# Row-tile runs shared by tokenizer squares and attention stages, with packed rests and a shorter rounding scale

## The edit

Tokenizer squares are split into full matmuls, half-row matmuls and the third chunk. W2, L, F1, F2 and F3 are issued inside the run of an attention stage, so that the half-row matmuls of both come together; F2 also joins its half-column matmuls with those of the key layer. The second image's result moves from the first PSUM bank to the second, and its readouts on ScalarE become two. The rests (last 64 channels) of query's and value's first layer are packed into one pair of units: four matmuls in place of six, and the order of the units is now key, query, value. The key offsets are computed in the bank of the key's second layer and read out by ScalarE in place of VectorE. The hidden rounding scale takes four steps a tile in place of five, with three more small operations once a pair (in the last two pairs three times a pair). The lists of all engines are laid anew; the drain has other extra matmuls in other places.

```diff
+                    mm(out_A(img), w[:, AA, :], chunks[img], start=True, stop=False, skip_group_check=True)
+
+            def square_rows(i, chunks, after):
+
+                w = w_sq[:, i]
+                for img in range(2):
+                    done = mm(out_A(img), w[HALF[img], B0A + img, :], chunks[2][HALF[img], :], start=False, stop=True,
+                              skip_group_check=True)
                 done.then_inc(after, 1)
-                mm(dstB, w[:, AB0, :], chunks[0], start=True, stop=False)
-                mm(dstB, w[:, AB1, :], chunks[1], start=False, stop=False)
-                mm(dstB, w[:, BB, :], chunks[2], start=False, stop=True).then_inc(after, 1)
-
-            def pointwise(i, srcA, srcB, full):
-                square(i, [srcA[0], srcA[1], srcB], [img_cols(pA, 0), img_cols(pA, 1)], pB[:, 0:N_PATCH],
-                       N_PATCH, full)
+
+            def square_columns(i, chunks):
+
+                w = w_sq[:, i]
+                for c in range(2):
+                    mm(out_B[HALF[c], :], w[:, AB0 + c, HALF[c]], chunks[c], start=False, stop=False,
+                       skip_group_check=True)
+
+            def square_rest(i, chunks, after, columns):
+
+                w = w_sq[:, i]
+                if not columns:
+                    for c in range(2):
+                        mm(out_B, w[:, AB0 + c, :], chunks[c], start=False, stop=False, skip_group_check=True)
+                mm(out_B, w[:, BB, :], chunks[2], start=False, stop=True, skip_group_check=True).then_inc(after, 1)
 
             def acc_chunks(layer):
                 s = ACC[layer]
-                return ([accA[s][:, 1 + img * IMG1:1 + img * IMG1 + N_PATCH] for img in range(2)],
-                        accB[s][:, 1:1 + N_PATCH])
+                return [*(accA[s][:, 1 + img * IMG1:1 + img * IMG1 + N_PATCH] for img in range(2)),
+                        accB[s][:, 1:1 + N_PATCH]]
 
...
 
-            def mlp_wide(a, name, u0, src):
+            def wide_full(a, name, u0, src):
 
                 w = w_sq[:, SQUARES.index(name)]
                 dst = [unit_bank(a, u0 + c)[:, 0:T] for c in range(2)]
                 for c in range(2):
                     unit_free(a, u0 + c)
-                    if u0 == U_Q1 and c == 0:
+                    if u0 == U_K1 and c == 0:
                         took(a, U_XT + 2)
-                    if u0 == U_K2 and c == 0 and first(a):
+                    mm(dst[c], w[:, AA, :], src[:, c, :], start=True, stop=False)
+
+            def wide_rows(a, name, u0, src):
+
+                w = w_sq[:, SQUARES.index(name)]
+                for c in range(2):
+                    mm(unit_bank(a, u0 + c)[:, 0:T], w[HALF[c], B0A + c, :], src[HALF[c], 2, :], start=False,
+                       stop=True).then_inc(at_full, 1)
+
+            def mlp_wide(a, name, u0, src):
+                wide_full(a, name, u0, src)
+                wide_rows(a, name, u0, src)
+
+            def rest_query_value(a):
+
+                w = w_sq[:, SQUARES.index("qw1")]
+                dst = [unit_bank(a, U_QV + c)[:, 0:T] for c in range(2)]
+                for c in range(2):
+                    unit_free(a, U_QV + c)
+                    if c == 0 and first(a):
                         pe.wait_ge(s_qkw, QK_STEPS)
-                    mm(dst[c], w[:, AA, :], src[:, c, :], start=True, stop=False)
+                    mm(dst[c], w[:, AB0 + c, :], xT[:, c, :], start=True, stop=False)
                 for c in range(2):
-                    mm(dst[c], w[HALF[c], B0A + c, :], src[HALF[c], 2, :], start=False, stop=True).then_inc(at_full, 1)
-
-            def mlp_half(a, name, u0, src):
+                    mm(dst[c], w[HALF[c], BB, :], xT[HALF[c], 2, :], start=False, stop=True).then_inc(at_full, 1)
+
+            def half_columns(a, name, u0, src):
 
                 w = w_sq[:, SQUARES.index(name)]
-                dst = unit_bank(a, u0 + 2)[:, 0:T]
                 unit_free(a, u0 + 2)
                 for c in range(2):
-                    mm(dst[HALF[c]], w[:, AB0 + c, HALF[c]], src[:, c, :], start=True, stop=False)
-                mm(dst, w[:, BB, :], src[:, 2, :], start=False, stop=True).then_inc(at_full, 1)
+                    mm(unit_bank(a, u0 + 2)[HALF[c], 0:T], w[:, AB0 + c, HALF[c]], src[:, c, :], start=True, stop=False)
+
+            def half_rest(a, name, u0, src):
+
+                w = w_sq[:, SQUARES.index(name)]
+                mm(unit_bank(a, u0 + 2)[:, 0:T], w[:, BB, :], src[:, 2, :], start=False, stop=True).then_inc(at_full, 1)
+
+            def offset_columns(a):
+
+                b = unit_bank(a, U_K2 + 2)
+                for t in range(2):
+                    for of, w in ((2, c_qk[:, 0:2]), (0, c_qk[:, 2:3]), (1, c_qk[:, 2:3])):
+                        at = R_AT + 2 * t + of % 2
+                        for h in range(2):
+                            lo = t * P + h * DB
+                            mm(b[HALF[h], at:at + (2 if of == 2 else 1)], hk[:, of, lo:lo + DB], w, start=False,
+                               stop=of == 1, skip_group_check=True)
+
+            def offset_rest(a):
+
+                r = unit_bank(a, U_K2 + 2)[0:ROWS[2], R_AT + 4:R_AT + 6]
+                mm(r, hk[:, 2, tok_cols(2)], c_qk[:, 0:2], start=False, stop=False, skip_group_check=True)
+                for img in range(2):
+                    mm(r[:, img:img + 1], hk[:, img, tok_cols(2)], c_qk[:, 2:3], start=False, stop=img == 1,
+                       skip_group_check=True)
+
+            def mlp_half(a, name, u0, src):
+                half_columns(a, name, u0, src)
+                if name == 'kw2':
+                    offset_columns(a)
+                    offset_rest(a)
+                half_rest(a, name, u0, src)
 
...
-                    pe.wait_ge(r_added, a)
-                layer_ready(a, L_)
-                pointwise(SQUARES.index("pl_pw"), *acc_chunks(L_), e_pw)
-
-            def layer_F1(b):
-                if not first(b):
-                    pe.wait_ge(z_step, (b - 1) * 4 + 1)
-                layer_ready(b, F1_)
-                pointwise(SQUARES.index("f1_pw"), *acc_chunks(F1_), h_pw)
-
-            def layer_F2(b):
-                if not last(b):
-                    pe.wait_ge(glob_saved, b + 2)
-                layer_ready(b, F2_)
-                pointwise(SQUARES.index("f2_pw"), *acc_chunks(F2_), h_pw)
+            def operands(s):
+
+                if s == W2_:
+                    return SQUARES.index("pg_w2"), [img_cols(g2A, 0), img_cols(g2A, 1), g2B[:, :]], e_pw
+                name = {G_: "pg_pw", L_: "pl_pw", F1_: "f1_pw", F2_: "f2_pw"}[s]
...
+                    pe.wait_ge(g_act, pair + 2)
+                if s != W2_:
+                    layer_ready(pair, s)
+
+            def layer(pair, s):
+                i, chunks, after = operands(s)
+                square_ready(pair, s)
+                square_full(i, chunks)
+                square_rows(i, chunks, after)
+                square_rest(i, chunks, after, False)
+
+            def wide_layer(a, name, u0, src, pair, s):
+                i, chunks, after = operands(s)
+                wide_full(a, name, u0, src)
+                square_ready(pair, s)
+                square_full(i, chunks)
+                wide_rows(a, name, u0, src)
+                square_rows(i, chunks, after)
+                square_rest(i, chunks, after, False)
+
+            def whole_layer(a, name, u0, src, pair, s):
+                i, chunks, after = operands(s)
+                wide_full(a, name, u0, src)
+                square_ready(pair, s)
+                square_full(i, chunks)
+                wide_rows(a, name, u0, src)
+                square_rows(i, chunks, after)
+                square_columns(i, chunks)
+                half_columns(a, name, u0, src)
+                square_rest(i, chunks, after, True)
+                half_rest(a, name, u0, src)
+
+            def scores_layer(a, pair, s):
+                i, chunks, after = operands(s)
+                scores_full(a)
+                square_ready(pair, s)
+                square_full(i, chunks)
+                scores_rows(a)
+                square_rows(i, chunks, after)
+                square_rest(i, chunks, after, False)
+
+            def wide_F3(a, name, u0, src, b):
+                wide_full(a, name, u0, src)
+                F3_full(b)
+                wide_rows(a, name, u0, src)
+                F3_rows(b)
 
             def layer_F3(b):
+                F3_full(b)
+                F3_rows(b)
+
+            def F3_full(b):
                 if not last(b):
...
-                    rounded_token_transposes(it - 6, 1)
-                if on[2]:
-                    embed_chunk(it - 2, EMB_LA, range(4, 6))
-                if on[6]:
-                    ffn_in(it - 6, 1)
-                if on[5]:
-                    scores(it - 5)
-                if on[6]:
-                    rounded_hidden_transposes(it - 6, 0)
...
+            def rest_out(a, c):
```

(150 more changed lines are left out.)

2311 lines of the change are left out of this document (1084 added, 1227 removed).

## The program it belongs to

```python
loc = conv(x, pl_w, pl_b, stride=16)
loc = dwconv(gelu(loc), pl_dw, pl_pw, pl_pwb)             # L
g = gelu(conv(wavelet_packet(x), pg_w1, pg_b1))
g = gelu(dwconv(g, pg_dw, pg_pw, pg_pwb))                 # G
glob = conv(g, pg_w2, pg_b2)                              # W2
h = (1.0 - gate) * loc + gate * glob
h = relu(dwconv(h, f1_dw, f1_pw, f1_pwb))                 # F1
h = relu(dwconv(h, f2_dw, f2_pw, f2_pwb))                 # F2
h = dwconv(loc + h, f3_dw, f3_pw, f3_pwb)                 # F3
h = concat([cls, layernorm(tokens(h))], txt)              # 325 tokens of 192
# attention on layernorm(h)
q, k, v = (gelu(x @ w1 + b1) @ w2 + b2 for each of the three)
y = ((q @ k.T / scale) * (0 <= i - j < 64)) @ v
h = h + layernorm(y)
# feed-forward on layernorm(h)
bitlinear(x, w, g): x_n = rmsnorm(x, g); s = 127 / max(max|x_n|, 1e-5)
                    return (clip(round(x_n * s), -128, 127) / s) @ ternary(w).T
up, gate = split(bitlinear(x, w_in, g_in))                # 192 -> 2 x 512
h = h + bitlinear(silu(gate) * up, w_out, g_out)          # 512 -> 192
```

## Baseline

| | |
|---|---|
| median of 3 | 1091.65 us (1091.4 to 1092.73) |
| profiled execution, its span | 1093.53 us, 1091.7 us |
| TensorE (PE) busy | 1023.6 us, 94% |
| VectorE (DVE) busy | 980.1 us, 90% |
| ScalarE (ACT) busy | 871.5 us, 80% |
| GpSimd (POOL) busy | 786.5 us, 72% |
| chain that ended last | PE 72%, DVE 18%, ACT 5%, issue 3%, POOL 1% |

### One profiled run, no edit

One profiled execution on the slowest core, in us unless ns is written; L12 is line 12 of the kernel. 1 busy time (PEld: TensorE's weight loads), 2 busy tenths in 40 slices (PEclk: granted clock), 3 DMA queues, 4 the chain that ended last, 5 costly groups with the idle time before them and its releaser, 6 DMA issues.

```text
span 1091.7 us, 19103 instructions
## 1 busy us (share of the span) xinstructions
PE 1023.6 (94%) x5644; PEld 707.4 (65%) x5694; DVE 980.1 (90%) x2859; ACT 871.5 (80%) x2167; POOL 786.5 (72%) x919
## 2 busy tenths in 40 slices
PE   5897999999999999999999999999999999898965
PEld 4664676666768576767667685767676676554622
DVE  1879778999999999999999999999999999888796
ACT  3637758797989899898979898998989787966645
POOL 3337567778788888878787888888787868774444
PEclk9979999999999999999999999999999999999998
DMA  9111000101001010101010010101010000000000
GB/s 359 53 45 44 8 31 19 51 5 59 15 21 53 21 53 21 53 12 58 5 62 12 21 53 21 53 21 53 12 59 5 24 9 18 12 17 12 22 13 23
DMA packets 23686, 41.14 MB, mean 38 GB/s; under 512 B 3648, under 2 KB 20384, under 8 KB 21280
## 3 DMA queue, kind: packets, MB, share of 16 engines
q1 hardware_dynamic: 23584, 39.93, 10.8%
HBM read 31.02 MB, written 7.99 MB: 36 GB/s over the span
## 4 chain that ended last, share of the span: by engine, by line
PE 72%; DVE 18%; ACT 5%; issue 3%; POOL 1%; DMA 0%; SPq 0%; DVEq 0%; ACTq 0%; POOLq 0%
PE bank L575 15%; PE bank L607 5%; PE bank L724 5%; PE bank L553 5%; PE bank L554 4%; DVE bank L2279 4%; PE bank L609 3%; PE bank L618 3%; PE bank L617 3%; PE bank L666 2%; PE bank L557 2%; PE bank L558 2%; PE bank L556 2%; PE bank L734 2%; PE bank L744 2%
## 5 line engine op out<-in xcount | busy, mean ns | idle before, releaser
L2279 DVE SCALAR_TENSOR_TENSOR bank<-padA,c_col,bank 128x406 f32<-128x406 f32 x560 | 358.5, 640 | 9.1
L575 PE MATMUL bank<-x_sb,w_emb 128*128 128x392 f32 x576 | 219.5, 510 | 3.9 <-ACT padB L1242 1.8
L1301 ACT ACTIVATE prod<-padB,c_col 128x196 f32<-128x196 f32 x432 | 176.5, 449 | 5.2 <-DVE padB L2291 2.6
L575 PEld LDWEIGHTS bank<-x_sb,w_emb 128*128 128x128 f32 x576 | 101.2, 193 | 61.0 <-issue 10.2
L1301 ACT ACTIVATE early<-padB,c_col 128x196 f32<-128x196 f32 x288 | 123.0, 449 | 15.4 <-POOL accB L3588 15.3
L3554 POOL TENSOR_TENSOR yg<-y_f,c_gout 128x512 f32<-128x512 f32 (+2 forms) x73 | 92.8, 1271 | 25.3 <-DVE y_f L2562 22.9
L553 PE MATMUL bank<-accA,w_sq 128*128 128x196 f32 x256 | 66.5, 341 | 8.6 <-DVE accA L2279 4.8
L724 PE MATMUL bank<-w_in,xq 128*128 128x512 bf16 (+2 forms) x253 | 68.3, 387 | 6.1 <-ACT xq L1367 4.2
L1373 ACT ACTIVATE th<-bank,sm 128x512 f32<-128x512 f32 (+2 forms) x73 | 49.8, 683 | 23.9 <-PE bank L724 23.8
L2269 DVE TENSOR_SCALAR bank<-padA,c_col 128x406 f32<-128x406 f32 x80 | 51.0, 638 | 19.3 <-ACT padA L1249 16.0
L3570 POOL TENSOR_TENSOR prod<-prod 128x392 f32<-128x392 f32 x48 | 48.9, 1019 | 25.8 <-ACT prod L1301 25.8
(11 more groups left out here) (320 smaller groups left out, 3021.4 us busy)
## 6 DMA issues: line engine op xcount, KB each, us to landing
x_sb<-xt SPq DMA_DIRECT2D x16, 1176.0 KB, 5.2
out<-o_sb SPq DMA_DIRECT2D x64, 96.0 KB, 1.8
w_sq<-squares SPq DMA_DIRECT2D x1, 3840.0 KB, 15.6
h_sb<-txt SPq DMA_DIRECT2D x32, 51.8 KB
out<-o_sb SPq DMA_DIRECT2D x32, 48.0 KB, 2.0
h_sb<-txt SPq DMA_DIRECT2D x32, 44.2 KB
w_in<-win SPq DMA_DIRECT2D x1, 1024.0 KB, 17.6
h<-h SPq DMA_DIRECT2D x16, 48.0 KB, 1.9
```

The costliest lines, as they stand in the source:

```text
L575: done = mm(pE[:, 0:2 * N_PATCH], w_emb[:, k, m, :], x_sb[:, k, :], start=k == 0, stop=k == KC - 1)
L1301: made = go(grid(prod[ACC[s] ^ 1][:, k, :]), tap_view(padB[min(s, 2)], SIDE, k), ACT.Copy, scale=tapcol(s, 1, k))
L2279: v.scalar_tensor_tensor(grid(acc if k == TAPS - 1 else run), tap_view(pad, ROWS_A, k), tapcol(s, 0, k), grid(run), ALU.mult, ALU.add).the ...
```

## On the chip

Slower: a run takes 0.68% more time than it did.

The kernel after took 1099.49 us (median of 4 runs, 1098.62 to 1100.98), beside 1091.53 us of the kernel before (1091.37 to 1092.73): a ratio of 1.0068, 95% interval 1.0054 to 1.0083. It is 8 us slower; the forecast was 1068.

What follows compares the result with a forecast made beforehand. TensorE's list was taken as the bound, VectorE right behind. Relieved TensorE leaves VectorE setting the turn, 1.7 us shorter: 20 us over some 12 turns, plus 3 in fill and drain, giving 1068 us, 8 times in 10 within 1055 to 1083.

Steps and rivals of the forecast that it cites:

- VectorE was right behind TensorE, with 1.8 us idle in a turn of 59.2.: Steady turns: TensorE's list sets a turn of about 59.2 us, idle some 0.3; VectorE follows with 1.8 us idle.
- VectorE gets 0.8 us a turn lighter and sets a turn of 57.5 us.: Steady turns: VectorE loses about 0.8 us net of 57.4 busy, becomes the bound; a turn takes 57.5 us, 1.7 less.
- The three new operations: VectorE, hidden rounding scale: three small operations gained per pair, counted against the removed scale steps and offsets; forecast 0.6 us.
- TensorE saves 3.3 us a turn.: TensorE's list in a steady turn: all its matmul savings sum to about 3.3 us.
- half-row matmuls of the squares: Four tokenizer squares on TensorE: second half-row matmul runs beside the first inside attention's run, 4 x 0.33 us a turn.
- F3: Last tokenizer step joined on TensorE: it shares the key's run, saving 0.35 us a turn.
- key offsets: TensorE: computing them in the bank of the key's second layer saves perhaps 0.1 us a turn.
- Query's and value's halves and rests: Query's and value's first layers on TensorE: from 2.88 to about 1.9 us a turn, saving 1.0.
- F2's column pair with the key's halves: TensorE: one square's half-column matmuls share the key layer's run, saving 0.33 + 0.2 us a turn.
- Shared runs might put in waits of 0.7 us a turn, to 1098 us.: Rival: new lists and joined runs delay VectorE's chain 0.7 us a turn beyond savings; 1098 us; chance of slower 0.08.
- ScalarE's term: ScalarE in a turn: about five more small operations, near 1 us, and it stays below VectorE.
- Fill and drain: Start and end of the kernel, where TensorE is less full: perhaps 3 us more saved.

## Review

### Why the prediction was wrong

The forecast was 1068 us (1055 to 1083) and the kernel took 1099.5, outside the range and on the other side of the 1091.5 before.

**The main cause.** VectorE's list stood only 0.3 us a turn behind TensorE's in the kernel before, and not 1.8. So taking work off TensorE had next to nothing to win, and the pieces that did it cost something of their own.

That there was hardly anything to win is shown by an experiment. With one 0.33 us matmul left out of each of the five squares of a turn, and nothing else changed in the kernel before, TensorE was busy 1.2 us a turn less, and the turn shrank by 0.3 (661.2 to 657.8 us in eleven); the kernel took 0.4% less than the kernel before on the same chip (1088.8 to 1093.3 us). The change relieves TensorE by 1.7 us a turn, but its eleven turns take 6 us more than that run's and its drain 5 us more, with 2.3 us of idle TensorE a turn, where that run has 1.2.

That the pieces cost something is shown by another. With the cut squares, the packed query and value rests and the moved key offsets, but nothing joined, and lists and scale as before, the kernel took 1132.5 us, 41 more than before: TensorE was as busy as ever (659.2 us in eleven turns, 657.2 before) and stood idle 2.3 us a turn, where it had been 0.4. With the joins and the new lists and still the old scale it took 1099.5, so these bring 33 us of the 41 back; the new scale changes nothing on top (1099.5). The 8 us that are left are the outcome. The 41 us is what these pieces cost in lists that were laid for others; which piece brings how much of it was not measured.

Where the loss sits, by the two traces: the fill is 3.0 us shorter, the eleven turns are 2.6 us longer and the drain is 5.5 us longer. In the turns VectorE's busy time grew by 3.3 us, which fits the 2.6; that is a reading and no experiment.

**"VectorE was right behind TensorE, with 1.8 us idle in a turn of 59.2."** This step failed first. Those 1.8 us were not slack: of them only 0.3 could be had, as the run with the lighter TensorE shows. The traces show why. Of VectorE's 21.6 us of idle time in eleven turns only 5.4 lie in gaps over 150 ns, which is 0.5 us a turn (in the kernel after 1.3 of 20.9). The rest are short gaps between its own operations: in both kernels a depthwise tap of 637 ns right behind another starts 680 ns after it (median), and any other operation behind a tap starts 548 ns after it. The turn itself was 60.1 us and not 59.2. And where VectorE was made busier in the kernel before, by the shorter scale alone, 1.0 us a turn more made the turn 1.0 us longer with TensorE's work unchanged.

**"VectorE gets 0.8 us a turn lighter and sets a turn of 57.5 us."** Wrong in sign: VectorE was busy 642.9 us in eleven turns, 639.7 before, so 0.3 us a turn more, with 42 instructions fewer. Durations of removed operations were summed (0.2 us each, 1.0 a turn), but one step of what is left became dearer (265 ns for 204), and an operation that overlaps its neighbours adds less than its duration. By what each adds to the busy time, the scale's steps took 1.55 us a turn in place of 1.87: 0.3 saved and not 1.0. The three new operations cost 0.5 (forecast 0.6) and the offsets brought 0.3 (forecast 0.4). The remaining 0.4 us more is spread over other stages in steps of 0.1 or so and has no shown cause. The shorter scale alone, put in the kernel before, made it 20 us slower (1111.4 us). It isn't the main cause of the outcome, though: with the old scale put back in the kernel after, the kernel took 1099.5 us, just as with the new one. There the turns and the fill were 4.8 us longer and the drain 4.2 us shorter, the drain at a higher granted clock (0.96 for 0.93).

One part of the scale's price in the kernel before has a holder. A new operation on 128x6 values took mostly 0.78 us in place of 0.23; in 12 of its 14 times it ended 0.03 us behind an addition of GpSimd that was running when it began. With its input moved to PSUM it took 0.22 beside the same addition, and the next operation, SBUF to SBUF, took 0.63 in place of 0.16. The Trainium skill, "SBUF — State Buffer", section "SBUF: two separate sides", says that of a VectorE operation in a two-port mode and one of GpSimd, whichever starts first holds the shared pair of ports as an exclusive lock for the whole instruction, and the other fully blocks. By that rule, the trace agrees: the small operation waits for the end of one that it overlaps, and one with a PSUM input doesn't (0.22 us beside the same addition). In the kernel after, the operation stands elsewhere in the lists and took 0.23 us in all eleven turns.

**"TensorE saves 3.3 us a turn."** It saved 1.7 of busy time. If each matmul counts with what it adds behind the one before it, most of the forecast's terms came about: half-row matmuls of the squares 1.4 us a turn less (forecast 1.3), F3 0.4 less (0.35), key offsets 0.5 less (0.1). Query's and value's halves and rests went from 2.9 to 2.1 us, 0.8 less (forecast 1.0), and F2's column pair with the key's halves brought 0.4 (forecast 0.53). What had no term is that other stages grew: the full matmuls behind the half-row ones of the squares by 1.0 us, the feed-forward's first matmuls from 4.2 to 4.8, the values from 3.5 to 3.9. Part of the squares' growth is the change of shape: two full matmuls behind half-row ones took 0.77 us, where two full ones usually took 0.66. The forecast had read 0.2 us for entering a shape and for leaving it, but its terms for the squares charge nothing for leaving. So L's square and the value stage saved 0.17 us together and not 0.33. The growth of the other two is in part one of counting: a matmul that starts behind a wait adds its whole 0.38 us where one in a row adds 0.22, and the trace before holds 187 of the 220 records of the feed-forward's first matmuls. The Trainium skill, "TensorEngine Tiling (Array Packing)", section "Key Properties", says that changing the tiling mode drains TensorE. By that rule, the trace agrees: a half-row pair took 0.54 us between full matmuls and 0.43 behind other half-row ones, and two full ones behind a half-row pair took 0.77 where 0.66 is usual, so about 0.1 us at a change, on leaving too. In the kernel after, TensorE also waits 6.6 us in 200 for the feed-forward's inputs and outputs, where all its waits had been 0.6.

**"Shared runs might put in waits of 0.7 us a turn, to 1098 us."** This was the rival, with 0.08 for slower, and its time is nearest to what was measured, in part by luck: the turn grew by 0.2 us and not by 0.7, and the 5.5 us of the drain were no part of it. Waits did come, but none ahead of a shared run in 400 to 600 us; they stand ahead of the feed-forward's matmuls. The joins themselves are worth much where the squares are already cut: with them undone and all else as after, the kernel took 1126.4 us, 27 more. Which of the new orders makes the 0.5 us a turn between the kernel after and the kernel before with a lighter TensorE wasn't isolated and stays open.

**ScalarE's term** was right: it was busy 1.0 us a turn more (599.09 for 587.68 us in eleven turns) and stayed below VectorE.

**Fill and drain** were to give 3 us together. The fill gave 3.0, but the drain took 5.5. TensorE was busy 2.5 us more in the drain (201.5 for 199.1 us), though the change takes work off it, and its granted clock there was 0.93 in place of 0.96 (0.77 in place of 0.87 from 1050 us on). Whether the lower clock lengthened the drain, or a TensorE that waited more got the lower clock, no run takes apart. With the drain's lists laid as before, the turn where one set of lists follows the other grew from 61.8 to 74.7 us and the kernel took 1118.8, which says nothing on the drain.

### What to carry to other kernels

Before pricing work taken from one engine, take a little of it away in the kernel as it is and measure the turn: here 1.2 us of TensorE's busy time were worth 0.3, which no sum of busy times showed. The same can be read from the trace: look at how much of the next engine's idle time lies in long gaps (0.5 of its 2.0 us a turn here), and not at all of it. Work taken away and work added can have different prices when two engines are level: of 1.0 to 1.2 us taken from one engine a quarter to a third came back, while in the kernel after 1.4 us more on TensorE, with the joins undone, went with a turn longer by 1.8. A part that is dear by itself (the scale, 20 us) can be free in other lists, so the price of a part in one order says little of it in another. Read fill, turns and drain apart: here the drain lost twice what the turns lost.

### What the runs showed of the hardware that was not expected

- An operation on 6 elements a partition, SBUF to SBUF, stood until a 1.02 us addition of GpSimd ended (0.78 for 0.23 us), and 12 of 12 such operations ended 0.03 us behind the addition that they met. The one before it, which also read PSUM, took 0.22 us beside the same addition, and moving the first to PSUM passed the wait to the next (0.63 for 0.16 us).
- Two half-row matmuls side by side of 196 columns, alone between full ones, took 0.54 us, 0.43 behind other half-row ones, and the two full ones behind them 0.77 in place of 0.66. A square cut this way and joined to nothing took 2.47 us, uncut 2.37.
- Idle time of an engine wasn't slack: VectorE stood idle 2.0 us a turn in the kernel before, and relieving TensorE gave 0.3; with TensorE idle 2.3 us a turn in the kernel after, undoing the joins put 1.4 us of work on it and the turn grew by 1.8 (that run moved the squares' results too).
- A drain with the same 1250 TensorE instructions kept TensorE busy 201.5 us at a granted clock of 0.93 and 197.5 us at 0.96.
